# Four score bands with a separate maximum product, routed pieces of 128 tokens, and identity products in the lead and at the end

## The diff under test

Bands go from two of 64 rows to four of 32 rows, which hold only terms; the maximum is subtracted by a product of its own (`subtract_max`, two rows, accumulated on the ST tile). Products come in groups of six each half slot: two for the exponential, two for the maximum, two subtractions. Routed tiles hold two pieces of 128 tokens, each with its own expert's weights: 72 pieces in 36 tiles, from slot 44. Scatters go at two a slot from slot 9, and each waits for the last but one before it. The gate products of eight batches become two batched ones with a turn. Zero fills of the operands and the rows of ones go. Identity products (`keep_busy`) are added in the lead, in the last slots and in the tail, and the tail is rearranged. The core of the diff:

```diff
-    PARTS, BAND, STEP = 2, 64, 8
-    TERMS = BAND - PARTS
-    COLS = HM // 2
+    PARTS, BAND, BANDS = 2, 32, 4
+    STEP = PARTS * PARTS
+    COLS = HM // BANDS
...
-    RT_TILES = BATCH * SEQ * TOPK // TOK + E - 1
+    PIECES = BATCH * SEQ * TOPK // P + E
+    RT_TILES = PIECES * P // TOK
...
-    RT_AT = [36 + 2 * r for r in range(RT_TILES)]
-    SH_AT = [0, 2, 4, 6, 8, 10, 12, 14, 18, 22, 26, 30, 34, 116, 122, 126]
+    RT_AT = [44 + 2 * r for r in range(RT_TILES)]
+    SH_AT = [0, 2, 8, 10, 12, 14, 18, 20, 24, 26, 30, 34, 38, 116, 120, 124]
...
-    SCAT0 = 7
+    Z_AT = [-7, -3]
+    SCAT0 = 9
...
+    def weigh_at(slot):
+        even = slot + 2 - slot % 2
+        if slot % 2 == 0 or even >= SLOTS or tile_at(even) is not None:
+            return even, 1
+        return (even, 3) if even % 4 == 0 else (even + 1, 1)
...
+                    gp.wait_ge(s_sc[n % 2], 16 * (n // 2))
                 G.indirect_dma_start(xs[:, :], bass.IndirectOffsetOnAxis(ap=slot_i[:, k, i:i + 1], axis=0),
-                                     xn[:, i, :], None).then_inc(s_sc, 16)
+                                     xn[:, i, :], None).then_inc(s_sc[n % 2], 16)
...
-                    for i in range(2 + slot % 2):
+                    for i in range(2):
                         if scat < TOPK * NT:
-                            gp.wait_ge(s_mx, 4 * (slot + LEAD) + 1 + i)
+                            gp.wait_ge(s_mx, 4 * (slot + LEAD) + 1 + 2 * i)
...
-            G.memset(qop[0][:, :, :].bitcast(f32), 0.0).then_inc(s_pads, 1)
+            G.memset(ones_r[:, :].bitcast(f32), 1.0).then_inc(s_ones, 1)
+            G.memset(wg[:, :], 0.0).then_inc(s_wg0, 1)
...
-            V.memset(kop[0][:, :, :].bitcast(f32), 0.0).then_inc(s_pads, 1)
...
-            def do_z(b):
-                bank = O if b < 2 else claim(1, s_eg, b)
-                pe.wait_ge(s_xTc, b + 1)
+            def do_z(g):
+                bank = claim(1, s_zc, g + 1)
+                pe.wait_ge(s_xTc, 4 * (g + 1))
+                for j in range(4):
+                    last = mm(bank[VW * j:VW * (j + 1), :], wg[:, :], xT[:, 4 * g + j, :], start=True, stop=True, tile_position=(0, VW * j))
...
-                c, t, at = 2 * (q // 4) + k // 2, q % 4, k % 2 * BAND
+                c, t, at = q // QT, q % QT, k * BAND
                 mm(st_bank(n)[:, :], kop[b % 2][at:at + BAND, c, t * P:(t + 1) * P], qop[b % 2][at:at + BAND, c, :],
-                   start=True, stop=True, tile_position=(at, 0)).then_inc(s_st, 1)
+                   start=True, stop=False, tile_position=(at, 0))
+
+            def subtract_max(slot, k):
+                n, c, at = 4 * slot + k, slot % QUADS // QT, k * BAND
+                mm(st_bank(n)[:, :], ones_r[at:at + PARTS, :], mop[at:at + PARTS, c, :],
+                   start=False, stop=True, tile_position=(at, 0)).then_inc(s_st, 1)
...
                 for c in range(FC):
                     at = side * FF + c * P
-                    last = mm(bank[:, c * TOK:(c + 1) * TOK], weights(j)[:, at:at + P], tokens(j), start=True, stop=True)
+                    if routed(j) is None:
+                        last = mm(bank[:, c * TOK:(c + 1) * TOK], wsh[:, at:at + P], tokens(j), start=True, stop=True)
+                    else:
+                        for i in range(2):
+                            last = mm(bank[:, c * TOK + i * P:c * TOK + (i + 1) * P], weights(j, i)[:, at:at + P],
+                                      tokens(j)[:, i * P:(i + 1) * P], start=True, stop=True)
...
-            keep_busy(80)
+            keep_busy(115)
...
-                    if 0 <= slot < SLOTS:
-                        score_exp(slot, k)
-                    if slot + LEAD < SLOTS:
-                        score_max(slot + LEAD, k)
+                    if slot < 0 and k == 0:
+                        for i in range(4):
+                            score_max(slot + LEAD, i)
+                        if -LEAD <= slot < -2:
+                            keep_busy(8, 2)
+                    if slot >= 0 and k % 2 == 1:
+                        for i in (k - 1, k):
+                            if slot < SLOTS:
+                                score_exp(slot, i)
+                        for i in (k - 1, k):
+                            if slot + LEAD < SLOTS:
+                                score_max(slot + LEAD, i)
+                        for i in (k - 1, k):
+                            if slot < SLOTS:
+                                subtract_max(slot, i)
+                    if k == 1 and RT_AT[-1] < slot < SLOTS and slot % 4 in (2, 3):
+                        keep_busy(6, 0)
```

More of the change, by code:

```diff
@@ L116, in differential_attention_moe_block @@
         bo_row = sb("bo_row", [P, D])
-        wg = sb("wg", [P, E])
+        wg = sb("wg", [P, VW])
         half = sb("half", [P, QT])
         wsh = sb("wsh", [P, 3 * FF])
-        wrt_all = sb("wrt_all", [P, NW * 3 * FF])
-        wrt = [wrt_all[:, i * 3 * FF:(i + 1) * 3 * FF] for i in range(NW)]
+        wrt_all = sb("wrt_all", [P, 2 * NW * 3 * FF])
+        wrt = [wrt_all[:, i * 3 * FF:(i + 1) * 3 * FF] for i in range(2 * NW)]
         base = sb("base", [P, NT, D])
@@ L136, in differential_attention_moe_block @@
         vop = [sb(f"vop{i}", [P, QT, H, VW]) for i in range(2)]
[L137 to L140, removed]
+        mop = sb("mop", [P, COLS, SEQ], f32r)
+        ones_r = sb("ones_r", [P, P], f32r)
+        rowmax = [sb(f"rowmax{i}", [P, BANDS, HC, QT]) for i in range(2)]
+        mparts = [sb(f"mparts{i}", [P, QT, PARTS, BANDS, HC], f32r) for i in range(2)]
+        mres = [sb(f"mres{i}", [P, QT, BANDS, HC]) for i in range(2)]
+        mrows = [sb(f"mrows{i}", [PARTS * BANDS * HC, SEQ]) for i in range(2)]
         probs = sb("probs", [P, NP, SEQ])
@@ L170, in differential_attention_moe_block, with y_rows @@
         ebase = sb("ebase", [P, E])
[L171 to L174, removed]
+        jrow = sb("jrow", [1, PIECES])
+        jge = sb("jge", [1, PIECES, E])
+        jexp = sb("jexp", [1, PIECES])
+        jidx = sb("jidx", [1, PIECES], i32)
         slot_i = sb("slot_i", [P, TOPK, NT], i32)
-        gbuf = [(qop[0] if b < BATCH // 2 else kop[0])[:, b % 4 * TOPK:b % 4 * TOPK + TOPK, :].bitcast(f32)
-                .rearrange("p k (t d) -> p k t d", d=D) for b in range(BATCH)]
+        def y_rows(b):
+            if b < BATCH // 2:
+                at = TOPK * SEQ * b
+                flat = xn[:, :, :].rearrange("p i d -> p (i d)")[:, at:at + TOPK * SEQ]
+                return flat.rearrange("p (k t d) -> p k t d", k=TOPK, d=D)
+            op = (qop[0] if b < BATCH - 2 else kop[0])[:, b % 2 * TOPK:b % 2 * TOPK + TOPK, :]
+            return op.bitcast(f32).rearrange("p k (t d) -> p k t d", d=D)
+        gbuf = [y_rows(b) for b in range(BATCH)]
         S = [pb(f"S{i}") for i in range(2)]
@@ L197, in differential_attention_moe_block @@
         s_xT, s_xTc, s_z, s_eg = sem("xT_ready"), sem("xT_copied"), sem("z_ready"), sem("gate_exp")
-        s_rt, s_pre, s_pc, s_sc = sem("route_steps"), sem("prefix_ready"), sem("prefix_copied"), sem("xs_scattered")
+        s_wg0, s_zc, s_zt = sem("wg_zeroed"), sem("z_copied"), sem("z_turned")
+        s_rt, s_pre, s_pc, s_sc = sem("route_steps"), sem("prefix_ready"), sem("prefix_copied"), [sem(f"xs_scattered{i}") for i in range(2)]
         s_q, s_k, s_v = sem("q_ready"), sem("k_ready"), sem("v_ready")
@@ L221, in differential_attention_moe_block @@
         R_HOT, R_IDX, R_LOAD, R_STEPS = 14, 33, 36, 41
-        R_DVE = {n: n for n in range(14)} | {
-            19: 19, 20: 20, 29: 23, 30: 24, 31: 25, 32: 26, 33: 27, 34: 28, 35: 29, 36: 30, 37: 31, 38: 32, 39: 33, 40: 34}
-        R_POOL = {n: 4 if n < 19 else 5 for n in (14, 15, 16, 17, 18, 21, 22, 23, 24, 25, 26, 27, 28)}
+        R_DVE = {n: n for n in range(14)} | {19: 24, 20: 25} | {n: n + 3 for n in range(29, 41)}
+        R_POOL = {n: 4 if n < 19 else 6 for n in (14, 15, 16, 17, 18, 21, 22, 23, 24, 25, 26, 27, 28)}
         def lay_part(engine, par, hf, src, parts, op, a, places):
@@ L254, in lay_m @@
             def lay_m(n):
-                par, hf = n // 2 % 2, n % 2
+                hf = n % 2
                 sp.wait_ge(s_mc, n + 1)
[L257 to L260, removed]
+                if n >= 2:
+                    sp.wait_ge(s_st, 32 * (n - 1))
+                for a in range(PARTS):
+                    src = a * BANDS * HC
+                    sp.dma_start(mop[a::BAND, HC * hf:HC * hf + HC, :].bitcast(f32),
+                                 mrows[n % 2][src:src + BANDS * HC, :]).then_inc(s_ml[hf], 16)
             def load_tile(r):
@@ L284, in store_out, with store_last @@
             def store_out(n):
[L285 to L288, removed]
+                sp.wait_ge(s_cmb, 8 * (n + 1))
                 sp.dma_start(out[n].rearrange("(t p) d -> p t d", p=P), base[:, QT * n:QT * n + QT, :]).then_inc(s_out, 16)
[L291 to L295, removed]
+            def store_last(h):
```

(77 more changed lines are left out.)

135 lines of the change are left out of this document (75 added, 60 removed).

## The program it belongs to

```python
xn = _layernorm(x)
# attention
qs = (xn @ Wq.T).reshape(b, s, 8, 2, 8); ks_ = (xn @ Wk.T).reshape(b, s, 8, 2, 8); vs = (xn @ Wv.T).reshape(b, s, 8, 16)
atts = softmax(einsum('bqhif,bkhif->ibhqk', qs, ks_) * 8 ** -0.5, axis=-1)
o = einsum('bhqk,bkhe->bqhe', atts[0] - diff_weight * atts[1], vs)
rms = rsqrt(mean(o * o, axis=(-2, -1), keepdims=True) + eps)
attn = ((o * rms * norm_w).reshape(b, s, 128) @ Wo.T + bo) * (1 - diff_weight)
# experts: one shared, 8 routed, two of them for each token
gates = sigmoid(xf @ Wg); vals, idx = top_k(gates, 2); vals = vals / vals.sum(-1)
shared = silu(xf @ Ws1) * (xf @ Ws3) @ Ws2
routed = sum over the two experts e of vals_e * (silu(xf @ We1[e]) * (xf @ We3[e])) @ We2[e]
out = x + attn + (shared + routed) / 3
```

## Where the time went without the edit

| | |
|---|---|
| median of 3 runs | 660.83 us (660.25 to 661.11) |
| the profiled execution, its own time | 659.88 us |
| its span in the trace | 658.1 us |
| TensorE busy (PE) | 616.2 us, 94% |
| TensorE weight loads (PEld) | 339.1 us, 52% |
| VectorE busy (DVE) | 484.9 us, 74% |
| ScalarE busy (ACT) | 411.2 us, 62% |
| GpSimd busy (POOL) | 237.9 us, 36% |
| mean granted TensorE clock | 0.928 |
| bytes read and written | 27.50 MB and 16.59 MB |

### Profiler output for the unedited kernel

How to read it: one execution, slowest core, us unless ns; L and a number is a source line. 1 busy time by engine, 2 the same in 40 slices (tenths; PEclk the granted TensorE clock), 3 DMA queues, 4 the chain that set the end, 5 groups by cost and what they waited for, 6 DMA issues and landing times.

```text
span 658.1 us, 11099 instructions
## 1 busy us (share of the span) xinstructions
PE 616.2 (94%) x3570; PEld 339.1 (52%) x3570; DVE 484.9 (74%) x1017; ACT 411.2 (62%) x820; POOL 237.9 (36%) x306
## 2 busy tenths in 40 slices
PE   7899989979988899999999999999999999999883
PEld 6475444534434445555555555555555555554342
DVE  7968868766856677877877787777877787777473
ACT  4633446645646556776767766776777676777571
POOL 7840055564754412223322233323323232234011
PEclk9655979997978989999999999999999999999897
DMA  6982311230122421326134522425133513203720
GB/s 192 190 136 94 92 50 51 77 107 30 39 65 65 125 66 51 107 76 178 45 103 121 146 82 83 109 94 157 47 105 93 171 57 92 69 18 91 213 80 17
DMA packets 54561, 62.26 MB, mean 95 GB/s; under 512 B 6856, under 2 KB 38600, under 8 KB 54504
## 3 DMA queue, kind: packets, MB, share of 16 engines
q1 hardware_dynamic: 49640, 51.68, 28.6%
q0 software_dynamic: 4544, 9.35, 4.4%
q10 hardware_dynamic: 320, 0.52, 0.4%
HBM read 27.50 MB, written 16.59 MB: 67 GB/s over the span
## 4 chain that ended last, share of the span: by engine, by line
PE 80%; DVE 8%; ACT 4%; issue 3%; another core or an unknown queue 3%; DMA 1%; POOL 1%; ACTq 0%; SPq 0%; DVEq 0%; POOLq 0%
PE O L1061 18%; PE ST L1049 17%; PE F L1095 15%; PE S L1030 8%; PE F L1107 8%; DVE rowmax L787 3%; PE F L1079 2%; PE F L1001 2%; ACT probs L608 2%; PE F L977 2%; PE F L1017 1%; DVE hid L814 1%; DVE hid L807 1%; PE ST L1030 1%
## 5 line engine op out<-in xcount | busy, mean ns | idle before, releaser
L787 DVE TENSOR_REDUCE rowmax<-S 128x1 f32<-128x512 f32 x490 | 316.0, 684 | 91.2 <-PE S L1030 65.6
L608 ACT ACTIVATE probs<-ST 128x512 f32<-128x512 f32 x490 | 266.2, 596 | 102.2 <-PE ST L1049 78.5
L1030 PE MATMUL S<-kop,qop 62*128 62x512 f32 x490 | 202.8, 490 | 5.6 <-DMA kop<-kparts 2.8
L1049 PE MATMUL ST<-qop,kop 64*128 64x512 f32 x490 | 191.2, 467 | 17.7 <-ACT probs L608 13.6
L1049 PEld LDWEIGHTS ST<-qop,kop 64*128 64x128 f32 x490 | 77.1, 191 | 118.8 <-ACT probs L608 71.3
L1061 PE MATMUL O<-probs,vop 128*32 128x512 f32 x1024 | 132.0, 636 | 0.0
L439 POOL DMA_INDIRECT yt<-ysb,xst x78 | 78.6, 1008 | 131.9 <-DMA yt<-ysb,xst 119.2
L1030 PEld LDWEIGHTS S<-kop,qop 62*128 62x128 f32 x490 | 81.6, 195 | 17.9 <-DVE rowmax L787 14.3
L1095 PE MATMUL F<-xsT,wrt_all 128*128 128x256 f32 x312 | 88.2, 405 | 0.0
L428 POOL DMA_INDIRECT xs<-xn,slot_i x64 | 62.4, 974 | 48.8 <-DVE rowmax L787 34.8
L1095 PEld LDWEIGHTS F<-xsT,wrt_all 128*128 128x128 f32 x312 | 52.8, 189 | 31.6 <-issue 27.5
(11 more groups left out here) (144 smaller groups left out, 569.8 us busy)
## 6 DMA issues: line engine op xcount, KB each, us to landing
wrt_all<-in_wexp SPq DMA_DIRECT2D x39, 384.0 KB
qop<-qparts SPq DMA_DIRECT2D x64, 128.0 KB
kop<-kparts SPq DMA_DIRECT2D x60, 128.0 KB
xs<-xst SPq DMA_DIRECT2D x13, 387.0 KB, 5.0
xst<-xs SPq DMA_DIRECT2D x39, 129.0 KB
base<-in_x SPq DMA_DIRECT2D x8, 256.0 KB, 4.3
qop<-yt SPq DMA_DIRECT2D x8, 256.0 KB, 5.0
kop<-yt SPq DMA_DIRECT2D x8, 256.0 KB, 5.0
```

The lines of the kernel that those rows point to most:

```text
L608: A(probs[:, n % NP, :], st_bank(n)[:, :], ACT.Exp, scale=SCALE).then_inc(s_p, 1)
L787: V.reduce_max(rowmax[hf][:, 1 - k % 2, q // 2 % HC, (2 * q + k // 2) % QT:(2 * q + k // 2) % QT + 1], s_bank(n)[:, :], AX).then_inc(s_mx, 1)
L1030: mm(s_bank(n)[:, :], qop[b % 2][at:at + TERMS, c, t * P:(t + 1) * P], kop[b % 2][at:at + TERMS, c, :], start=True, stop=True, tile_positi ...
L1049: mm(st_bank(n)[:, :], kop[b % 2][at:at + BAND, c, t * P:(t + 1) * P], qop[b % 2][at:at + BAND, c, :], start=True, stop=True, tile_positio ...
```

## Timing with the edit

The edit cost 0.71% of the run time.

The changed kernel takes 664.12 us (median of 24 runs, 660.57 to 671.84) against 660.79 us before (24 runs, 656.94 to 663.67). The ratio is 1.0071, with a 95% interval of 1.0047 to 1.0094: slower by 0.7%, where 634 us had been forecast. The profiled execution took 669.95 us, at the upper end; its span is 667.7 us and its mean granted TensorE clock 0.925. From run to run the time follows that clock: the runs at 0.925 took 668 to 670 us, those at 0.937 took 660.6 to 662.3 us.

What follows compares the result with a forecast made beforehand. The prediction took TensorE to set the pace in the long middle, time being its summed work per slot. From 660.8 us, +5 - 10 - 10 - 3 - 7 - 2 gave 634 us, 80% range 610 to 668 us.

Steps and rivals of the forecast that it cites:

- the two ways to end slower: Middle: four bands not running side by side, near 720 us, or new products half hidden, 672 us; slower had chance 0.21.
- The bands, +5 us: Middle: four bands side by side still need two turns each half slot, as before; +5 us for filling and draining.
- the strongest way to end slower: Middle: four bands do not run side by side, new products add 0.7 us per slot; near 720 us; slower 0.21 overall.
- Its milder form: Middle: the new products are half hidden, ending at 672 us; no chance of its own, slower 0.21 overall.
- Three fewer tiles, −10 us: Routed tiles: each takes 3.4 us of up sides and down products, so three fewer save 10 us.
- freer scatters, −7 us: Between 120 and 240 us: TensorE waits 12.6 us for exponentials; two scatters in flight should free 7 us.
- The split into pieces of 128 tokens is free: Routed tiles: products of 128 tokens cost about half of those of 256, so splitting adds no time.
- The lead, −10 us: Lead: two batched gate products replace six, identity products should lift the half clock; about 10 us less.
- Dropped zero fills, −3 us: Start of the kernel: leaving out the zero fills gives 3 us.
- The end, −2 us: End of the kernel: the change there gives 2 us.

## Looking back

### Why the prediction was wrong

**The main cause.** The forecast was 634 us, 27 us faster; the kernel took 664.1 us, 3 us more than before. What the change saved was lost because its narrow products (subtraction products of two rows and, less firmly shown, score products of 32) let TensorE run at the lower of its two clock levels for much of the first 44 slots, where expert tiles are few. In the profile of the changed kernel 82 us of that stage are at 1.2 GHz; with the same tiles and scatters, but the old bands of 64 rows, order and lead, 12 us are, the stage takes 189 us instead of 220 us, and the kernel 640.0 us instead of 664.1 us. Where the clock is up in both the stage runs at the same speed (slots 20 to 24: 16.0 and 16.3 us); where it is down it does not (slots 32 to 36, 16.5 of 22.8 us at the lower level in the changed kernel, 15.8 us with none at it in the other). That 70 us more of lower clock cost 31 us is 0.45 us for each, if all of it is put down to the clock; with the same products and another bank in the lead, 17 us less of lower clock went with 7.4 us less, 0.44 us for each. The Trainium skill (TensorE: Matmul & The Clock Gate, Terms) puts the penalty at the time at the lower clock times one minus its ratio, which would be half; the traces come near it, within what waits hide.

The subtraction products were tested in two ways. With zeros in 30 more rows of each, at no cost in TensorE's time, the lower level had 41 us instead of 82 in the first 44 slots and the kernel took 647.6 us. With them left out it had 41 us too, and the kernel took 622.7 us. So half of the time at the lower clock hangs on the two-row products. That the rest is the 32-row score products' is shown less firmly: with the old bands in the change's order, which have no subtraction either, the lower level had 22 us and the kernel took 642.8 us; that is one trace against one, and the two kernels differ in the lead and the tail as well. The spread from run to run does not make the main effect: worked out from each run's mean clock (twice what it lacks of 1, times the span), the changed kernel spent 78 to 106 us of its whole span at the lower level, and the one with filled rows 35 to 56 us in its four runs. 360 identity products in slots without a tile brought the stage's 82 us to 14 us and the kernel to 651.8 us. What the chip measures to set the clock was not determined, and why it was up in some spells and down in others of the same kernel stays open.

That 664 us lies inside the stated 610 to 668 us is luck: no term of the sum and neither of the two ways to end slower had this loss.

**The sum, step by step.**

- *The bands, +5 us, two turns of a band each half slot as before.* The turns were right, for the middle: four score products side by side take 0.44 us instead of 0.66, and the new subtraction brings it to 0.67; slots 44 to 112 take 306.9 us against 305.0. The step that failed is that the bands were priced by turns at full clock alone: in place of +5 us, the whole change took 24 us more than its routing part did alone, and 31 of the 33 us between the two traces are in slots 0 to 44, where the clock is down. The loss the forecast had as the strongest way to end slower, bands that do not run side by side, did not happen; the loss came from the clock, which the forecast looked at only in the lead. (Its milder form, half of 90 us lost and 32 us saved, comes to 674 us and not to 672.) The subtraction products by themselves were dear: leaving them out took 41 us off the kernel, 14.5 us of it in slots 44 to 112 and 25 us, the clock's part included, in slots 0 to 44.
- *Three fewer tiles, −10 us, and freer scatters, −7 us.* Right in the sum: with the routing part alone the kernel took 640.0 us against 659.3 us before on the same chip, 19 us less. In part that is luck. Slots 0 to 44 became 31 us shorter, of which some 14 us are the clock's by an estimate (32 us less at the lower level, at 0.45 us each), and the forecast had no such term; slots 44 to 112 became 7 us longer. In the changed kernel TensorE's waits for exponentials fell from 12.6 to 4.9 us as forecast, and all that the routing saved in slots 0 to 44 was given back to the lower clock: they took 220 us before and after.
- *The split into pieces of 128 tokens is free.* As good as right: the products of one side of a routed tile took 1.16 us, before 1.13 us, and most pairs of slots in the middle 8.70 us, before 8.68 us. With the routing alone slots 44 to 112 took 312.2 us against 305.0, but that kernel has two sets of routed weights where the kernel before and the changed one have three. TensorE waited there 3.8 us for the loads of tiles' tokens, which it did not in the kernel before or in the changed one; what else made it longer was not tried.
- *The lead, −10 us.* Its pace did improve: from the second slot's first row maximum to the tenth after it, 31 us against 35 us before. But the first identity products wait 7.2 us for a bank that is free only when the second batch's k has been copied, and the first exponential started at 63.3 us instead of 59.5. With another bank for them it started at 56.5 us and the kernel took 657.8 us. Even so the lead gains 3 us, not 10.
- *Dropped zero fills, −3 us.* They left the path: the first 512 normalised tokens were ready at 7.9 us, before at 10.0 us. But nothing came of it: the first row maximum starts at 22.2 us, before at 22.1. The chain of waits shows what took their place:

```profile
1.82 9.42 PE O L988 x115
11.24 0.46 PE F L994 x4
```

  The 115 identity products at the start (80 before) end at 11.24 us, and only behind them come the first transposes (before: at 10.18 us). The first score product waits for a layout DMA of k in both kernels and starts at 21.7 us, before at 21.3. Of the 16 layout DMAs of the first batch 14 now stand in one queue, before 12; they are issued there at some 0.6 us each, from 14.4 to 24.3 us. The copies of the second batch's q and k wait for the last of them, and the first identity products of the lead (the wait of 7.2 us) for those copies.
- *The end, −2 us.* The part behind the last exponential fell from 16.1 to 13.9 us, as forecast, but slots 112 to 128 rose from 57.6 to 63.3 us, since routed tiles end one pair of slots later (five expert tiles stand there instead of four) and the last four slots took 14.0 us instead of 10.8. From slot 112 on the kernel is 3.5 us slower, not 2 us faster. Without the subtraction products those four took 12.4 us; so part of that is the longer way from score product to exponential.

### What to carry to other kernels

Before you narrow TensorE's products to run more of them side by side, read the granted clock of the stages in which they are not packed among wide products: turns saved at 2.4 GHz can be lost at 1.2 GHz, and a TensorE that is busy for 39 of 40 us may be slow rather than full. If a narrow product has rows to spare, filling them with zeros can be free in time and still pay (here some 17 us of 664). When one change has several parts, run the part that was forecast to gain by itself: here a 19 us gain lay hidden under a 24 us loss.

### What was not expected of the hardware

- TensorE can be busy without a gap and still run at the lower clock: from 230 to 247 us in the changed kernel it was busy for 17.00 of 17.00 us at a granted clock of 0.51.
- Rows that hold only zeros changed the clock: the same products with 32 rows instead of 2 had 41 us instead of 82 at the lower level in the first 44 slots, with equal durations (0.40 us a pair) in the middle.
- Taking products away can raise the clock: without the 512 two-row products the lower level had 41 us as well, instead of 82.
- Four products of 32 rows and 512 columns on four bands let the next work start after 0.44 us, four of 62 and 64 rows on two bands after 0.66 us. The Trainium skill (TensorE: Matmul & The Clock Gate, Measured speedup vs the span model) gives 3.07 times for four such tiles against one after another; no run here has them one after another, and against two at a time the gain was 1.5 times.
- The mean granted clock of a run tells its time: in the changed kernel 0.925 went with 668 to 670 us, 0.932 with 663.4 to 665.1 us and 0.941 with 660.5 us.
